# Smaller first loads in a one-layer language tower: the rotation's table and the weights of q, k and v are loaded behind the embedding gathers, and the mask's zeros are set on chip

## The chip, the cores and the metric

The kernel runs on the 8 cores of one Trainium2 chip. Each core takes 4 of the 32 sequences and works alone; nothing is exchanged between cores. The metric is the device time of the slowest core, in microseconds (us). TensorE is called PE here, VectorE DVE, ScalarE ACT, GpSimd POOL, and SP is the engine that only issues transfers.

## The reference, cut to what matters

The input is 32 sequences of 512 token ids. With C = 256, 16 heads of size 16 and float32 throughout:

```python
# embedding: three tables (5000 rows of 256, 10000 of 64, 10000 of 16), each with its own projection to 256
h = sum over the tables i of where(id in bucket i, t_i[id - lo_i] @ w_i, 0)
# attention
x = layernorm(h)
q, k, v = x @ wq.T + bq, x @ wk.T + bk, x @ wv.T + bv     # in 16 heads
q, k = rope(q), rope(k)                                    # cos and sin of position, halves of a head
att = softmax(where(causal, q @ k.T / 4, -inf))
h = h + (att @ v) @ wp.T + bp
# feed-forward with a token shift
x = layernorm(h); x_prev = x shifted by one position
xr = mu_r * x + (1 - mu_r) * x_prev;  xk = mu_k * x + (1 - mu_k) * x_prev
h = h + sigmoid(xr @ W_r.T) * (relu(xk @ W_k.T)**2 @ W_v.T)
```

## The kernel before, in words

One core handles its 4 sequences ("batches" 0 to 3 below). A batch has four blocks of 128 tokens. The host lays the three tables into one table of 336 columns (256 + 64 + 16), and the three projections into one matrix of 336 rows, padded with zeros to 384, so that one gathered row times one matrix gives the embedding.

Every engine runs a fixed list of steps, written out by hand in `ORDER` (lines 62 to 136); a step is a name and a key (the batch, or for attention the group of four heads), and an engine waits only on semaphores inside a step. There is no planner at run time. If a step waits, everything behind it on its engine waits too.

What happens at the start of a core, where the change lies:

- **SP** (lines 382 to 390) issues the token ids, `cst` (line 385, 320 KB: the identity, three blocks of zeros and the triangular mask, side by side), and `wtok` in two parts (lines 386 and 387, 256 and 128 KB). Its list goes on with `loadqkv` (lines 303 to 306): the weights of q, k and v (768 KB), their biases (2 KB, on the same semaphore) and the rotation's table `rope` (512 KB). `loadrest` (line 309) waits for the fourth gather and then issues the seven remaining loads, 1 MB in all. The next items on SP are the stack copies `sh0.0` (line 340), which wait for the rotated q and k.
- **DVE** turns the ids into row numbers (`idx`), sets tiles to constants, then takes `wqkv` (line 870: the low part of the weights of q, k and v), `s10` (line 815: layer norm statistics of the first half of batch 0), `cast` (lines 851 to 862: small bf16 copies of identity and mask), `s11` (the second half), and later the rotation (line 902).
- **POOL** issues the gathers (line 989), one for each block of 128 tokens: the four of batch 0, then a memset of the stack of q (`qset`), then two of batch 1 (each waits until PE has transposed the block that it overwrites), then the layer norm's reciprocal root (`p10`).
- **PE** runs 20 idle matmuls, then `E0`, `E1` (line 478: transposes of gathered blocks), `h0` (line 489: the embedding product of two blocks in three chunks of 128 rows of `wtok`), `E3`, `E2`, `h1`, the transposes `x0`, `x1` of the normalised h, and the products `R0`, `I0` of q and k (line 511).
- **ACT** runs `E0`, `E1` (line 639: copies out of PSUM), `wqkv` (line 735: the rounded part of the weights of q, k and v), `h0` (line 647: h out of PSUM), `E3`, `E2`, `n10` (line 731: the normalisation), `h1`, and so on.

The heads' q and k are then copied into stacks for a split-precision product (line 340), the row maxima follow (`M`, lines 426 and 834), then the exponentials (`U`), the product with v (`V`), and the feed-forward part, batch after batch with parts of neighbouring batches between them. DVE adds the mask to the maxima tiles from `cst[:, 1:, :]`, 512 columns of which the first 384 are the zeros.

All loads and copies that SP issues share one DMA queue (q1 in the profile); POOL's gathers have another (q0). Both run on the same 16 DMA engines.

Of the kernel before, what the change touches and what calls it, by code (L numbers as in the profile page):

```python
# [6 lines left out]
ALU = mybir.AluOpType  # L7
# [9 lines left out]
P = 128  # L17
# [7 lines left out]
HG = 4  # L25
# [4 lines left out]
EC = (EW + P - 1) // P  # L30
ROWS = 25000
# [116 lines left out]
def count_results():  # L148

    slot, place, turn = {}, {}, {}  # L150
    seen = dict.fromkeys(SLOTS, 0)
    for u in ORDER["pe"]:
        if len(u) == 3:
# [13 lines left out]
def tower(nc, ids, table, w_tok, w_qkv, b_qk, w_p, b_v, b_p, w_r, w_k, w_v, mu, cos_sin, consts, out):  # L167
    with ExitStack() as ctx:
# [68 lines left out]
        ids_in, tok_in, cst_in, qkv_in, rope_in, rest_in = (sem(f"{x}_in") for x in ("ids", "tok", "cst", "qkv", "rope", "rest"))  # L237
# [60 lines left out]


        def sync_part(sp, item, key):  # L300
            b = G = key
            g = G % NG
            if item == "loadqkv":
                sp.dma_start(stage, w_qkv.rearrange("(k p) c -> p k c", p=P)).then_inc(qkv_in, 16)
                sp.dma_start(bqk[:], b_qk).then_inc(qkv_in, 16)
                sp.dma_start(rope[:], cos_sin).then_inc(rope_in, 16)
            elif item == "loadrest":
# [12 lines left out]
            elif item[:2] in ("sh", "sl"):  # L320

                c, part = int(item[2]), int(item[1] == "l")
                if b == 0:
                    sp.wait_ge(stack_set, 2)
                if part == 0:
                    sp.wait_ge(qk_hi_done, KC * b + c + 1)
                else:
                    sp.wait_ge(qk_lo_done, KC * b + c + 1)

                if b > 0:  # L330
                    last = NG * (b - 1) + 2 * c + 1
                    sp.wait_ge(filled, max(place(f"M{k}", last) for k in range(NM)))
                    sp.wait_ge(filled, max(place(f"U{k}", last) for k in range(NE)))
                src = (qk_hi, qk_lo)[part]
                for k in range(3):
                    for s, (stack, of) in enumerate(((qs, Q_PART[k]), (ks, K_PART[k]))):
                        if of != part:
                            continue
                        for j in range(2):
                            sp.dma_start(stack[2 * k + j:P:8, HG * c:HG * c + HG, :].bitcast(F32),  # L340
                                         src[R64 * s:R64 * s + R64, c, j, :].bitcast(F32)).then_inc((hi_in, lo_in)[part][c], 16)
# [56 lines left out]
        def tensor_part(pe, item, key, *_):  # L398
            b = G = key
            g = G % NG  # L400
            if item[0] == "M":
# [3 lines left out]
                if k == 0:  # L405
                    if G == 0:
                        pe.wait_ge(cast_done, 1)
# [62 lines left out]
            elif item[0] == "E":  # L470
                tb = int(item[1])
                slot_free(pe, item, key)
                if b == 0:
                    pe.wait_ge(cst_in, 16)
# [603 lines left out]
```

## Time and profile before

| what | value |
|---|---|
| time, median of 3 runs | 299.12 us (298.47 to 299.37) |
| the profiled execution's own time | 296.25 us |
| its span, slowest core (core 0) | 294.5 us; the 8 cores: 290.5 to 294.5 us |
| busy share of the span: PE, DVE, ACT, POOL | 87%, 72%, 59%, 57% |
| chain that ended last: PE, DVE, DMA, ACT, POOL, SP's queue | 44%, 14%, 14%, 9%, 6%, 5% |
| of the chain, the gathers of embedding rows | 4% |
| HBM read by a core | 7.42 MB |

The span is the time from a core's first to its last instruction in one profiled execution; the execution's own time holds what lies around it. "Busy" counts the time in which an engine worked on at least one instruction. The chain is followed back from the last instruction, at each step to what released it. "Us to landing" is the time from the start of a transfer's issue to its last piece's arrival. The page's 40 slices show PE little busy in the first two slices (15 us), with the DMA engines busy 6 to 9 tenths there.

### The profile page before, as it was taken

What the parts mean: (1) busy time and instruction counts of PE and PEld (TensorE: products, weight loads), DVE (VectorE), ACT (ScalarE), POOL (GpSimd) and SP (SyncE); (2) the same over time, 40 slices, a digit from 0 to 9 for tenths busy, and PEclk for the clock granted to TensorE, in tenths of its full rate; (3) what the DMA queues carried; (4) which work ended last, traced back from release to release, by engine and by line L of the source; (5) the groups of instructions that cost most, each with busy time, mean ns of one, the idle gap of its engine ahead of it and who ended that gap; (6) DMA issues with size and microseconds to landing.
All of it is one profiled execution on the core that took longest, in us unless ns stands there. A gap on an engine that the chain in (4) does not pass through costs nothing.

```text
span 294.5 us, 5957 instructions; the slowest of 8 cores (290.5 to 294.5 us)
## 1 busy us (share of the span) xinstructions
PE 255.5 (87%) x2018; PEld 170.6 (58%) x2018; DVE 211.2 (72%) x531; ACT 173.5 (59%) x276; POOL 167.4 (57%) x211
## 2 busy tenths in 40 slices
PE   7077799898988989998899999998799998888884
PEld 3055578565444445466665686663547655557873
DVE  6026376899977866887788879977776977366774
ACT  1035356437385486466689765758736687875671
POOL 4624456955638627353787488276754884657310
PEclk9759999999999978999999999999669999999799
DMA  6987569731019325222411341251242121000013
GB/s 125 196 84 179 44 73 216 122 102 52 4 39 186 85 56 182 60 55 68 152 28 40 126 125 60 73 179 46 60 138 75 31 87 40 2 2 0 2 36 107
DMA packets 19571, 24.58 MB, mean 83 GB/s; under 512 B 6837, under 2 KB 10806, under 8 KB 19542
## 3 DMA queue, kind: packets, MB, share of 16 engines
q1 hardware_dynamic: 18774, 21.46, 25.9%
q0 software_dynamic: 768, 2.75, 9.5%
q8 instruction: 16, 0.26, 0.4%
q14 instruction: 13, 0.11, 0.1%
HBM read 7.42 MB, written 2.20 MB: 33 GB/s over the span
## 4 chain that ended last, share of the span: by engine, by line
PE 44%; DVE 14%; DMA 14%; ACT 9%; issue 6%; POOL 6%; SPq 5%; ACTq 0%; DVEq 0%; POOLq 0%
PE ps_pv L457 6%; SPq L340 5%; PE ps_L L566 4%; DMA emb<-in_table,row_id 4%; DMA qs<-qk_lo 4%; PE ps_L L511 4%; ACT probs L620 3%; DVE rot L902 3%; DMA inv_rows<-inv_dram 3%; DVE ps_B L834 2%; PE ps_A L489 2%; DMA inv_dram<-inv_sums 2%; PE ps_C L443 2%; PE ps_B L426 2%; POOL ln_rstd L1001 2%
## 5 line engine op out<-in xcount | busy, mean ns | idle before, releaser
L981 POOL TENSOR_SCALAR_AFFINE_SELECT probs<-probs 128x512 f32<-128x512 f32 x64 | 40.5, 647 | 44.6 <-ACT probs L620 44.5
L457 PE MATMUL ps_pv<-probs,vx 128*17 128x128 f32 (+3 forms) x512 | 46.0, 456 | 1.2 <-POOL probs L981 0.7
L620 ACT ACTIVATE probs<-ps_C 128x1024 f32<-128x1024 f32 (+2 forms) x35 | 29.3, 837 | 8.0 <-PE ps_C L443 7.8
L620 ACT ACTIVATE probs<-ps_B 128x1024 f32<-128x1024 f32 (+2 forms) x32 | 28.6, 893 | 8.3 <-PE ps_B L443 8.3
L620 ACT ACTIVATE probs<-ps_A 128x1024 f32<-128x1024 f32 (+2 forms) x29 | 26.4, 911 | 10.0 <-PE ps_A L443 9.9
L834 DVE CUSTOM_DVE_ANT_0 ps_A<-ps_A,cst 128x512 f32<-128x512 f32 (+1 forms) x46 | 28.1, 653 | 4.5 <-PE ps_A L426 4.5
L834 DVE CUSTOM_DVE_ANT_0 ps_C<-ps_C,cst 128x512 f32<-128x512 f32 (+1 forms) x44 | 26.9, 653 | 4.5 <-PE ps_C L426 4.4
L834 DVE CUSTOM_DVE_ANT_0 ps_B<-ps_B,cst 128x384 f32<-128x384 f32 (+1 forms) x38 | 22.9, 644 | 6.0 <-PE ps_B L426 5.9
L989 POOL DMA_INDIRECT emb<-in_table,row_id x16 | 16.0, 1001 | 17.1 <-PE ps_L L478 4.9
L457 PEld LDWEIGHTS ps_pv<-probs,vx 128*17 128x17 f32 x512 | 10.1, 96 | 17.3 <-issue 7.9
L805 POOL TENSOR_TENSOR mix_lo<-mix_k,mix_hi 128x512 fp32r<-128x512 f32 x9 | 11.6, 1290 | 11.9 <-ACT mix_hi L692 5.9
L443 PE MATMUL ps_C<-qs,ks 64*128 64x128 f32 (+3 forms) x90 | 15.9, 387 | 2.4 <-ACT probs L620 2.1
L834 DVE DVE_READ_ACCUMULATOR2_ANT rowmax<- 128x1 f32 x128 | 17.8, 139 | 0.0
L902 DVE SCALAR_TENSOR_TENSOR rot<-ps_L,bqk,rope 128x512 f32<-128x512 f32 x22 | 15.5, 744 | 3.2 <-PE ps_L L511 2.6
L765 POOL TENSOR_TENSOR qk_lo<-rot,qk_hi 128x1024 fp32r<-128x1024 f32 x6 | 14.2, 2372 | 4.5 <-ACT qk_hi L669 4.5
L627 ACT ACTIVATE y_raw<-ps_pv 128x512 f32<-128x512 f32 x16 | 9.5, 596 | 11.7 <-PE ps_pv L457 11.7
L426 PE MATMUL ps_B<-ks,qs 62*128 62x128 f32 (+3 forms) x94 | 15.0, 364 | 0.5 <-DMA qs<-qk_lo 0.5
L426 PE MATMUL ps_A<-ks,qs 62*128 62x512 f32 (+3 forms) x86 | 14.6, 372 | 0.9 <-DMA qs<-qk_lo 0.6
L443 PE MATMUL ps_A<-qs,ks 64*128 64x256 f32 (+3 forms) x82 | 13.1, 364 | 1.9 <-DVE rowmax L834 0.8
L443 PE MATMUL ps_B<-qs,ks 64*128 64x256 f32 (+3 forms) x84 | 14.0, 368 | 0.5 <-DVE rowmax L834 0.5
L426 PE MATMUL ps_C<-ks,qs 62*128 62x256 f32 (+3 forms) x76 | 13.9, 398 | 0.5 <-DVE rowmax L834 0.5
L443 PEld LDWEIGHTS ps_C<-qs,ks 64*128 64x128 f32 x90 | 8.5, 203 | 9.4 <-issue 4.2
(361 smaller groups left out, 693.0 us busy)
## 6 DMA issues: line engine op xcount, KB each, us to landing
qs<-qk_hi SPq DMA_DIRECT2D x32, 128.0 KB, 2.6
ks<-qk_hi SPq DMA_DIRECT2D x32, 128.0 KB, 2.6
ks<-qk_lo SPq DMA_DIRECT2D x16, 128.0 KB, 2.6
qs<-qk_lo SPq DMA_DIRECT2D x16, 128.0 KB, 2.6
y<-y_raw SPq DMA_DIRECT2D x48, 32.0 KB
inv_rows<-inv_dram SPq DMA_DIRECT2D x12, 128.0 KB
out_h<-gate SPq DMA_DIRECT2D x6, 256.0 KB, 2.2
probs<-in_w_qkv SPq DMA_DIRECT2D x1, 768.0 KB, 6.7
```

What stands on the lines that cost most here:

```text
L340: sp.dma_start(stack[2 * k + j:P:8, HG * c:HG * c + HG, :].bitcast(F32), src[R64 * s:R64 * s + R64, c, j, :].bitcast(F32)).then_inc((hi_in ...
L426: mm = pe.matmul(tiles[e][:, j, :], qs[R64 * e:R64 * e + KQK, hp, P * tb:P * tb + P], ks[R64 * e:R64 * e + KQK, hp, 0:width], start=not se ...
L443: mm = pe.matmul(bank(item, key, e)[:, width * j:width * j + width], ks[rows, hp, P * sbk:P * sbk + P], qs[rows, hp, P * sbk:T], start=(j ...
L457: mm = pe.matmul(ps_pv[32 * hd:32 * hd + D + 1, P * sbk:T], vx[par][:, sbk, HG * g + hd, :], probs[sbk][:, hd % 2, hd // 2, :], start=(sbk ...
L511: mm = pe.matmul(bank(item, key), w[:, k, col:col + P], x[:, k, :], start=(m == 0), stop=(m == len(products) - 1))
L566: mm = pe.matmul(bank(item, key)[:, C * j:C * j + C], x[:, k, P * tb:P * tb + P], w[:, k, :], start=(m == 0), stop=(m == len(products) - 1))
L620: act.activation(to, src, ACT.Exp, scale=SCALE).then_inc(emptied[SLOT[item, key]], 1)
L765: engine.tensor_tensor(qk_lo[:, c], rot[0][:], qk_hi[:, c].bitcast(F32), ALU.subtract).then_inc(qk_lo_done, 1)
L834: dve.tensor_tensor_reduce(out=src, in0=src, in1=mask[:, T - width:T], scale=1.0, scalar=LOWEST, op0=ALU.add, op1=ALU.max, accum_out=rowma ...
L902: dve.scalar_tensor_tensor(out=rot[m][:, j, :], in0=bank(item, key), scalar=bqk[:, 2 * c + j:2 * c + j + 1], in1=rope[:, m, :], op0=ALU.ad ...
L981: pool.affine_select(out=diag, in_=diag, compare_op=ALU.is_ge, fill=0.0, base=0, pattern=[[0, HG], [1, P]], channel_multiplier=-1).then_in ...
L989: pool.indirect_dma_start(out=emb[:, tb, 0:EW], out_offset=None, in_=table, in_offset=bass.IndirectOffsetOnAxis(ap=row_id[:, TB * b + tb:T ...
```

## The change

Five edits act on what runs. The identity and the mask become two loads of 64 KB each, with a semaphore for each; the identity stays second in SP's order. The second load of `wtok` brings only the 80 rows that are there (80 KB), and the embedding product's third chunk is cut to 80 rows on both operands. `loadqkv` waits for the second gather before it issues the weights and biases of q, k and v. A new step `loadrope`, between `loadqkv` and `loadrest`, waits for the fourth gather and issues the rotation's table and the mask. The `cast` step on DVE waits for both the identity and the mask, and sets the mask's zeros with a memset of 384 columns; PE's first maximum waits for all casts. The lists of PE, DVE, ACT and POOL are as before. The stack copies and the normalisation move into functions of their own (`stack_copies`, `normalise`), and a filler item for PE and a branch for DVE are added that no list uses.

```diff
+EL = EW - (EC - 1) * P
 ORDER = {
     "sp": (
-        "loadqkv.0 loadrest.0 sh0.0 sl0.0 neg.0 sh1.0 mh.0 ml.0 sl1.0 mh.1 ml.1 yo.0 mh.2 ml.2 sh0.1 sl0.1 mh.3 yo.1 "
+        "loadqkv.0 loadrope.0 loadrest.0 sh0.0 sl0.0 neg.0 sh1.0 mh.0 ml.0 sl1.0 mh.1 ml.1 yo.0 mh.2 ml.2 sh0.1 sl0.1 "
...
+        def stack_copies(engine, c, part, b, halves):
+            if b == 0:
+                engine.wait_ge(stack_set, 2)
+            engine.wait_ge((qk_hi_done, qk_lo_done)[part], KC * b + c + 1)
...
             if item == "loadqkv":
+
+                sp.wait_ge(gathered[1], 16)
                 sp.dma_start(stage, w_qkv.rearrange("(k p) c -> p k c", p=P)).then_inc(qkv_in, 16)
                 sp.dma_start(bqk[:], b_qk).then_inc(qkv_in, 16)
+            elif item == "loadrope":
+                sp.wait_ge(gathered[TB - 1], 16)
                 sp.dma_start(rope[:], cos_sin).then_inc(rope_in, 16)
+                sp.dma_start(cst[:, TB, :], consts[:, 1, :]).then_inc(tri_in, 16)
             elif item == "loadrest":
 
                 sp.wait_ge(gathered[TB - 1], 16)
...
             sp.dma_start(ids_sb[:], ids).then_inc(ids_in, 16)
-            sp.dma_start(cst[:], consts).then_inc(cst_in, 16)
+            sp.dma_start(cst[:, 0, :], consts[:, 0, :]).then_inc(eye_in, 16)
             sp.dma_start(wtok[:, 0:EC - 1, :], w_tok[0:(EC - 1) * P, :].rearrange("(k p) c -> p k c", p=P)).then_inc(tok_in, 16)
-            sp.dma_start(wtok[:, EC - 1, :], w_tok[(EC - 1) * P:EC * P, :]).then_inc(tok_in, 16)
+            sp.dma_start(wtok[0:EL, EC - 1, :], w_tok[(EC - 1) * P:EW, :]).then_inc(tok_in, 16)
...
                     if G == 0:
-                        pe.wait_ge(cast_done, 1)
+                        pe.wait_ge(cast_done, 2)
...
                     for c in range(EC):
-                        mm = pe.matmul(bank(item, key)[:, C * j:C * j + C], embT[:, tb, c, :], wtok[:, c, :],
+                        n = P if c < EC - 1 else EL
+                        mm = pe.matmul(bank(item, key)[:, C * j:C * j + C], embT[0:n, tb, c, :], wtok[0:n, c, :],
                                        start=(c == 0), stop=(c == EC - 1))
...
             elif item == "cast":
 
-                dve.wait_ge(cst_in, 16)
+                dve.wait_ge(eye_in, 16)
+                dve.wait_ge(tri_in, 16)
+                dve.memset(cst[:, 1:TB, :], 0.0)
                 dve.memset(mbf[:], 0.0).then_inc(cast_done, 1)
...
-    w_tok = np.concatenate([arr("L0_tok_w0"), arr("L0_tok_w1"), arr("L0_tok_w2"), np.zeros((EC * P - EW, C), f)], axis=0)
+    w_tok = np.concatenate([arr("L0_tok_w0"), arr("L0_tok_w1"), arr("L0_tok_w2")], axis=0)
...
-    consts = np.stack([np.eye(P, dtype=f)] + [np.zeros((P, P), f)] * (TB - 1) + [np.triu(np.full((P, P), MASKED, f), 1)], axis=1)
+    consts = np.stack([np.eye(P, dtype=f), np.triu(np.full((P, P), MASKED, f), 1)], axis=1)
```

## Rows read from the trace of the kernel before

**Rows 1.** Chain of waits, core 0, 0 to 60 us: start, us, what.
```profile
5.06 11.86 DMA emb<-in_table,row_id
...
17.92 4.13 PE ps_A L489 x12
...
47.65 6.04 DMA qs<-qk_lo
```

**Rows 2.** Spans and granted clock of the cores, two of eight.
```profile
core 3: 290.5 us, clock 0.958
...
core 6: 292.4 us, clock 0.958
```

**Rows 3.** Timeline of PE, first embedding product of batch 1: core 3, then core 6.
```profile
35.06 2.82 PE L489 MATMUL ps_B<-wtok,embT 128*128 128x256 f32 x12
...
37.16 1.09 PE L489 MATMUL ps_B<-wtok,embT 128*128 128x256 f32 x4
```

**Rows 4.** Timeline of ACT, core 0, 0 to 60 us: start, us, what, idle before.
```profile
18.35 1.47 ACT L735 ACTIVATE wqkv_hi<-probs 128x1536 fp32r<-128x1536 f32 x1
22.08 0.60 ACT L647 ACTIVATE h<-ps_A 128x512 f32<-128x512 f32 x1 [2.25 <-PE ps_A L489]
```

**Rows 5.** Timeline of DVE, core 0, 0 to 60 us.
```profile
19.86 1.76 DVE L870 TENSOR_TENSOR wqkv_lo<-probs,wqkv_hi 128x1536 fp32r<-128x1536 f32 x1 [12.35 <-ACT wqkv_hi L735]
22.71 0.75 DVE L815 BATCH_NORM_STATS2 ln_stats<-h 128x6 f32<-128x256 f32 x2 [1.09 <-ACT h L647]
...
27.15 0.75 DVE L815 BATCH_NORM_STATS2 ln_stats<-h 128x6 f32<-128x256 f32 x2 [1.25 <-ACT h L647]
```

**Rows 6.** Timeline of POOL, core 0, 0 to 60 us (six gathers start before 20 us).
```profile
3.55 1.21 POOL L989 DMA_INDIRECT emb<-in_table,row_id  x1 [3.04 <-DVE row_id L848]
...
7.56 0.94 POOL L989 DMA_INDIRECT emb<-in_table,row_id  x1 [0.30 <-issue]
8.50 3.53 POOL L993 MEMSET qs<- 128x4096 f32 x1
...
18.20 0.95 POOL L989 DMA_INDIRECT emb<-in_table,row_id  x1 [1.84 <-PE ps_L L478]
```

**Rows 7.** Line 989's landings: issues at 3.55, 7.56, 18.20; last, core 5's at 29.60.
```profile
DMA to landing us min/median/max: 10.6/10.6/10.6
...
DMA to landing us min/median/max: 13.5/13.5/13.5
...
DMA to landing us min/median/max: 7.4/7.4/7.4
...
DMA to landing us min/median/max: 3.7/3.7/3.7
```

**Rows 8.** DMA issues, 0 to 60 us: count, KB each, us to landing.
```profile
rope<-in_cos_sin SPq DMA_DIRECT2D x1, 512.0 KB, 16.3
...
ids_sb<-in_ids SPq DMA_DIRECT2D x1, 8.0 KB, 2.0
bqk<-in_b_qk SPq DMA_DIRECT2D x1, 2.0 KB, 10.7
```

**Rows 9.** Timeline of SP, core 0.
```profile
3.69 1.29 SPq L306 DMA_DIRECT2D rope<-in_cos_sin  x1
...
40.36 1.30 SPq L340 DMA_DIRECT2D qs<-qk_hi  x2
```

**Rows 10.** DMA queues: q1 in 6:9, 9:12, 12:15; then all, and q0, in 40.36:44.
```profile
q1 hardware_dynamic: 455, 0.76, 98.4%
...
q1 hardware_dynamic: 218, 0.49, 59.8%
...
q1 hardware_dynamic: 29, 0.10, 28.7%
...
DMA packets 49, 0.18 MB, mean 49 GB/s; under 512 B 16, under 2 KB 16, under 8 KB 49
...
q0 software_dynamic: 49, 0.18, 63.1%
```

More of the change, by code:

```diff
@@ L152, in count_results @@
     for u in ORDER["pe"]:
-        if len(u) == 3:
+        if len(u) == 3 and u[2] in SLOTS:
             unit = u[:2]
@@ L297, in bank @@
             return ps[SLOT[step, key]][:, e, :]
+        def stack_copies(engine, c, part, b, halves):
+            if b == 0:
+                engine.wait_ge(stack_set, 2)
+            engine.wait_ge((qk_hi_done, qk_lo_done)[part], KC * b + c + 1)
+            if b > 0:
+                last = NG * (b - 1) + 2 * c + 1
+                engine.wait_ge(filled, max(place(f"M{k}", last) for k in range(NM)))
+                engine.wait_ge(filled, max(place(f"U{k}", last) for k in range(NE)))
+            src = (qk_hi, qk_lo)[part]
+            for k in range(3):
+                for s, (stack, of) in enumerate(((qs, Q_PART[k]), (ks, K_PART[k]))):
+                    if of != part:
+                        continue
+                    for j in halves:
+                        engine.dma_start(stack[2 * k + j:P:8, HG * c:HG * c + HG, :].bitcast(F32),
+                                         src[R64 * s:R64 * s + R64, c, j, :].bitcast(F32)).then_inc((hi_in, lo_in)[part][c], 16)
         def sync_part(sp, item, key):
@@ L320, in sync_part @@
             elif item[:2] in ("sh", "sl"):
[L322 to L341, printed above, removed]
+                stack_copies(sp, int(item[2]), int(item[1] == "l"), b, (0, 1))
             elif item in ("mh", "ml"):
@@ L396, in slot_free, with tensor_part @@
                 pe.wait_ge(emptied[SLOT[unit]], v)
-        def tensor_part(pe, item, key, *_):
+        def tensor_part(pe, item, key, how=""):
             b = G = key
@@ L579, in tensor_part @@
                 mm.then_inc(filled, 1)
+            elif item[:4] == "fill":
+                if key > 0:
+                    pe.wait_ge(y_out, key)
+                for _ in range(int(how)):
+                    pe.matmul(ps_pv[:].rearrange("p (k t) -> p k t", t=P), warm[:], warm[:].unsqueeze(1).to_broadcast([P, TB, P]),
+                              start=True, stop=True, skip_group_check=True)
             elif item == "warm":
@@ L600, in _, with normalise @@
                 tensor_part(pe, *unit)
+        def normalise(engine, item, b):
+            j, u = int(item[1]) - 1, int(item[2])
+            x, to = (h, xn) if j == 0 else (h1[own(b)], gate[own(b)])
+            engine.wait_ge(ln_shift[j], TB * b + 2 * u + 2)
+            if b > 0 and j == 0:
+                engine.wait_ge(filled, place(f"x{u}", b - 1))
+            elif turn(b) > 0:
+                engine.wait_ge(stored, 32 * b)
+            for tb in (2 * u, 2 * u + 1):
+                shift, rstd = (ln[j][name][:, tb:tb + 1] for name in ("shift", "rstd"))
+                if engine is nc.scalar:
+                    step = engine.activation(to[:, tb, :], x[:, tb, :], ACT.Identity, bias=shift, scale=rstd)
+                else:
+                    step = engine.tensor_scalar(to[:, tb, :], x[:, tb, :], rstd, shift, ALU.mult, ALU.add)
+                step.then_inc(ln_out[j][u], 1)
         def scalar_part(act, item, key):
@@ L721, in scalar_part @@
             elif item[0] == "n":
-                j, u = int(item[1]) - 1, int(item[2])
-                x, to = (h, xn) if j == 0 else (h1[own(b)], gate[own(b)])
-                act.wait_ge(ln_shift[j], TB * b + 2 * u + 2)
-                if b > 0 and j == 0:
-                    act.wait_ge(filled, place(f"x{u}", b - 1))
-                elif turn(b) > 0:
-                    act.wait_ge(stored, 32 * b)
-                for tb in (2 * u, 2 * u + 1):
-                    act.activation(to[:, tb, :], x[:, tb, :], ACT.Identity, bias=ln[j]["shift"][:, tb:tb + 1],
-                                   scale=ln[j]["rstd"][:, tb:tb + 1]).then_inc(ln_out[j][u], 1)
+                normalise(act, item, key)
             elif item == "wqkv":
@@ L879, in vector_part @@
                 dve.tensor_scalar(mu_less[:], muc[:], -1.0, None, ALU.add).then_inc(mu_set, 1)
+            elif item[0] == "n" and item[1] in "12":
+                normalise(dve, item, b)
             elif item[0] == "s" and item[1] in "12":
```

5 lines of the change are left out of this document (3 added, 2 removed), and 8 rows, old and new, of the table ORDER.

## The prediction

> **What bounds the kernel now.** I read the chain of waits first. It opens with the gathers of embedding rows: the chain sits on them from 5.06 to 16.92 us, then goes through the first embedding product, the two layer norms of batch 0, the q/k products, the rotation and the stack copies, and the first maximum tile starts only at 53.8 us, when a copy issued at 47.65 has landed [rows 1]. So the first 54 us are one serial chain, and each step of it is late because the one before is. The order of every engine is written out by hand, so a shift of the start should travel to the end. The other cores show that: the embedding product of batch 1 starts on core 3 at 35.06 and on core 6 at 37.16, 2.1 us apart, and their spans are 290.5 and 292.4, 1.9 apart [rows 2, 3]. I take 1 us for 1 us.
>
> Next the timelines of ScalarE and VectorE around the head of the chain. The weights of q, k and v sit on the chain's two engines, ahead of the chain's own steps: ScalarE rounds them (1.47 us at 18.35) before it copies h out (22.08) [rows 4], and VectorE takes the rest of the rounding (1.76 us at 19.86) before it starts the layer norm (22.71) [rows 5]. Both were free to do it: their last piece, the 2 KB of biases on the same semaphore, is issued just ahead of the rotation's table (3.69) and lands 10.7 us later, by 14.4 [rows 8, 9]. VectorE then idles 1.09 us for h [rows 5]. So the weights are early now, and the gathers late.
>
> Then the transfers. The first gather is issued at 3.55 and lands at 14.15, the fourth at 7.56 and lands at 21.1, the sixth (two of batch 1 follow directly) at 18.20 and lands at 25.6 [rows 6, 7]. From the first to the sixth landing that is 11.45 / 5 = 2.3 us each. While they run the two DMA queues share badly: the loads' queue (q1) moves 0.76 MB in 6 to 9 us, 253 GB/s, 0.49 MB in 9 to 12, 163 GB/s, but only 0.10 MB in 12 to 15, 33 GB/s, although the rotation's table (issued 3.69) is under way until 20.0 [rows 8 to 10].
>
> **The change part by part.** The loads ahead of and beside the first gathers fall from 2.03 MB to 0.41 MB (64 KB of identity, 256 and 80 KB of embedding weights). What this gives the gathers: the first lands between 3.7 us (core 5's at 29.60, with nothing around it) and 10.6 us (as now) after its issue [rows 7]; a gather with one just ahead of it takes 7.4. All cores gather at this moment, so I take 5: 8.5 us. At 2.3 each the second lands at 10.8, the fourth at 15.4. POOL's next two gathers wait for the memset that ends at 12.03 [rows 6] and for transposes that can now run at 8.5 and 10.8, so they are queued by 14.2, before the fourth is in: the stream has no gap, and the sixth lands at 20.0 instead of 25.6.
>
> The weights (0.79 MB) are issued by SP when the second gather is in, at 10.8. The first load of all, 8 KB, lands 2.0 us after its issue [rows 8], so their bytes can move from about 12.4. By how much do they move beside the stream? The nearest rows for a load *issued into* running gathers are the stack copies: the first is issued at 40.36, and up to 44 us all 49 packets that move are the gathers' (q0), none q1's [rows 9, 10]. The nearest for a load that was queued before them: the 33 GB/s. So by 20.0 between 0 and 0.25 MB are in, and the remaining 0.54 to 0.79 MB take 2.1 to 3.1 us at 253 GB/s: the weights land at 22.1 to 23.1. I take 22.0, since the stream thins out on most DMA engines before its last landing.
>
> What hangs on it: ScalarE's rounding is third in its order, ahead of the copy of h, and VectorE's is ahead of the layer norm. The norm starts 1.51 + 1.76 = 3.3 us after the weights land [rows 4, 5], at 25.3, where it started at 22.71: **+2.6 us**. Break-even is a landing at 22.71 - 3.3 = 19.4. Behind the blocked ScalarE stand the copy of h and the copies for the second half, so that half moves with it (27.15 is 4.44 behind 22.71 today [rows 5]). The earlier gathers gain nothing of their own: h will lie finished in PSUM.
>
> The rotation's table (512 KB) and the mask (64 KB) are issued when the fourth gather is in, 15.4 to 17.2, and queue behind the weights: 0.59 MB at 253 GB/s is 2.3 us, in at about 24.4. The rotation reads the table after the first q/k product, which moves with the rest: free. The mask is awaited by the casts on VectorE, between the two norms; the casts (23.75 to 25.90) leave 1.25 us before the second norm [rows 5]. They would start at 26.4, so the mask has 2 us to spare. The new memset of 384 columns stands among them; POOL's of 4096 columns took 3.53 us [rows 6], a like share of that is 0.33, and between none and twice that much it stays inside the 1.25: nothing, and 0.33 if that cover were gone. The seven remaining loads queue behind the mask; SP then has nothing to issue until the stack copies at 40.36 [rows 9], so they cost nothing, nor does SP's longer wait.
>
> The third chunk of each embedding product now has 80 rows instead of 128; its columns stay 256. The trace shows no such pair; the bounds are no gain and a third of the 4.13 us of the first product [rows 1], 1.4. I take none: that product ends by 16, six microseconds before ScalarE can read it. The PE's wait for all casts (2 instead of 1) is passed long before the first maximum. The functions moved out and the new filler item are in no order that runs.
>
> Sum on the profiled execution: span 294.5, 296.25 with what lies around it; + 2.6 = 298.9. The runs' median, 299.12, lies 2.87 above that execution, so the forecast is 299.12 + 2.6 = **301.7 us**. With a landing at 20.7 to 24.5 (the first gather 3.7 to 7.4 after issue) it is 300.4 to 304.2.
>
> A rule that speaks against this sum: the Trainium skill, "DMA: Bandwidth & Descriptors", section "Queues, rings and completion order", says that each DMA engine takes turns between its queues, a packet at a time. By it the weights would not be held; the window from 40.36 to 44 us, without one packet of q1, disagrees, and that from 9 to 12 us agrees [rows 10]. What it would give is the first rival.
>
> **The rivals.** (1) *The weights flow beside the gathers.* At the 163 GB/s of 9 to 12 us, 0.79 MB take 4.9 us from 12.4: landing 17.3, 2.1 before break-even, **297.0 us**. For it: that window, and the biases were in by 13.9 with two gathers under way. Against it: those bytes had been queued before the first gather packet moved, and in the next window the same queue fell to 33 GB/s. This is the rule above.
> (2) *It cancels.* The gathers, alone on the engines, run at 2.0 us each and let the weights through in between: the sixth lands at 18.5, the weights soon behind it, 18.5 to 20.3, **299.1**. For it: today's 2.3 holds some loads. Against it: from the fourth landing to the sixth, 21.1 to 25.6, with the loads all but gone, it is still 2.25 each.
> (3) *The mask decides.* If the table and the mask move at 33 GB/s or so after the weights, the casts wait on VectorE, and the second norm with them. It decides from a mask later than 29.75 - 2.5 = 27.2 us; at 29 it costs 1.8 more, **303.5**. For it: the table needed 16.3 us today [rows 8]. Against it: no gather is issued between the sixth and the norm, so the queue should be free from 20.
>
> **How the numbers follow.** Forecast 0.52, rival 1 0.20, rival 2 0.18, rival 3 0.10. A difference under 0.3%, 0.9 us, can't be told from none here. Slower by more: 0.49 of the forecast, 0.03 of rival 2, 0.09 of rival 3, 0.61. Faster: 0.18 of rival 1, 0.03 of rival 2, 0.21. The rest, 0.18, is no difference. The range goes from rival 1's 297.0 to 304.3; the forecast's own is 300.4 to 304.2.
>
> **What would show it.** In the changed profile: the first gather lands near 8.5, the sixth near 20; q1 moves almost nothing between 12.4 and 20; ScalarE's rounding of the weights starts at 22.0 after a wait for their DMA, and h waits for it; the first norm starts at 25.3. A rounding that starts before 19.4 makes the forecast wrong, and so does a second norm that waits for the casts.

## The result, and the profile after

The changed kernel took 302.57 us (median of 4 runs, 301.61 to 304.43) beside 298.80 us of the kernel before, measured next to it (4 runs, 297.34 to 299.37): ratio 1.0168, 95% interval 1.0118 to 1.0219. It is slower, by 3.8 us by the medians and 5.0 by the ratio; forecast were 2.6 (301.7 us, own range 300.4 to 304.2). Run once more on another chip it was slower by 1.41% (0.97 to 1.85).

The spans rose on every core; the slowest is again core 0, and those that answer [rows 2] are the second and third line:

```profile
core 0: 299.9 us, clock 0.931
...
core 3: 295.3 us, clock 0.941
...
core 6: 296.5 us, clock 0.942
```

The chain of waits of the changed kernel, core 0 (start, us, what), beside [rows 1]:

```profile
4.69 8.52 DMA emb<-in_table,row_id
13.23 0.39 SPq L326
...
13.66 10.67 DMA bqk<-in_b_qk
...
24.36 1.48 ACT wqkv_hi L756
25.84 0.48 ACT h L678
26.32 0.77 ACT embT L670 x2
...
27.23 5.47 PE ps_L L496 x12
```

Where the chain went from the gathers straight into the first embedding product, it now goes from the second gather to SP's issue of the weights, waits 10.67 us until the last piece of the weights and biases is in (the two loads count on one semaphore, and the view names the later one, the 2 KB of biases), and goes on through ScalarE's rounding. The embedding product of the first half is in no line of it; the second half's (line 496, twelve matmuls) is, at nearly twice its earlier duration.

VectorE's timeline, core 0 (start, us, what, in brackets the idle time before it and what ended it), beside [rows 5]:

```profile
25.87 1.76 DVE L893 TENSOR_TENSOR wqkv_lo<-probs,wqkv_hi 128x1536 fp32r<-128x1536 f32 x1 [18.73 <-ACT wqkv_hi L756]
27.55 0.74 DVE L836 BATCH_NORM_STATS2 ln_stats<-h 128x6 f32<-128x256 f32 x2
...
28.60 0.38 DVE L874 MEMSET cst<- 128x384 f32 x1
...
33.35 0.75 DVE L836 BATCH_NORM_STATS2 ln_stats<-h 128x6 f32<-128x256 f32 x2 [2.26 <-ACT h L678]
```

VectorE idles 18.73 us for the weights, and the first norm comes at 27.55 instead of 22.71. The casts follow without a wait on this core: the mask had landed 0.3 us before. The second norm is 5.80 us behind the first, not 4.44.

TensorE's timeline, core 0: the second embedding product of the first batch in the kernel before, then both of that batch in the changed kernel:

```profile
23.58 2.83 PE L489 MATMUL ps_L<-wtok,embT 128*128 128x256 f32 x12 [0.89 <-ACT embT L639]
...
14.01 5.33 PE L496 MATMUL ps_A<-wtok,embT 128*128 128x256 f32 x12
...
27.23 5.46 PE L496 MATMUL ps_L<-wtok,embT 128*128 128x256 f32 x12 [7.08 <-ACT embT L670]
```

The first lies finished in PSUM from 19.3 to 25.74. The second follows 7.08 us of idleness and takes 5.46 us, where it took 2.83 in the kernel before. The granted clock is 0.50 of full speed, the 1.2 GHz level, in the stretch just ahead of it and in that in which it starts (windows of 3 us; behind the window's length the fields are the busy time of PE, its weight loads, DVE, ACT and POOL, the granted clock, the DMA share, GB/s):

```profile
21.00:24.00 3.00, 0.00 (x0) 0.00 (x0) 0.00 (x0) 0.00 (x0) 0.00 (x0) 0.82 0.93 197
24.00:27.00 3.00, 0.00 (x0) 0.00 (x0) 1.13 (x1) 2.65 (x4) 0.00 (x0) 0.50 0.88 260
27.00:30.00 3.00, 2.77 (x7) 2.27 (x8) 2.86 (x11) 0.08 (x1) 1.15 (x3) 0.50 0.62 202
```

One table for all runs stands here. R0 is the first q/k product, M0 the first maximum tile on VectorE, and h1 below is the embedding product of the second half. The table has the means over the eight cores' timelines, in us, of the profiled execution: ScalarE's rounding of the weights, first norm, first cast of the mask, second norm, R0, first rotated result, M0; then the time against the kernel before, with its interval. The run with held gathers was profiled while one die was slower than the other, so its row is read only up to the second norm.

| kernel | rounding | norm 1 | casts | norm 2 | R0 | rot | M0 | time, % |
|---|---|---|---|---|---|---|---|---|
| before | 17.3 | 21.9 | 23.3 | 27.0 | 33.2 | 35.2 | 54.8 | |
| changed | 22.6 | 25.8 | 28.3 | 31.5 | 37.7 | 40.3 | 59.9 | +1.68 (1.18 to 2.19) |
| changed, again | 20.6 | 23.8 | 27.7 | 29.7 | 36.0 | 38.1 | 58.3 | +1.41 (0.97 to 1.85) |
| no wait for the weights | 15.1 | 20.0 | 26.8 | 28.6 | 35.6 | 38.2 | 58.4 | +1.06 (0.74 to 1.39) |
| wait for the weights alone | 23.6 | 26.8 | 28.1 | 32.1 | 38.3 | 40.6 | 59.9 | +1.91 (1.46 to 2.36) |
| that, with filling | 24.0 | 27.2 | 28.5 | 32.1 | 38.4 | 40.2 | 59.7 | +1.71 (1.20 to 2.23) |
| no holds | 15.9 | 20.3 | 22.1 | 25.5 | 31.7 | 33.7 | 54.2 | +0.04 (-0.30 to 0.37) |
| small loads alone | 17.0 | 21.9 | 23.6 | 26.8 | 33.4 | 35.2 | 55.4 | +0.34 (0.02 to 0.65) |
| held gathers | 19.6 | 22.8 | 24.6 | 28.0 | | | | +0.44 (0.04 to 0.85) |
| changed, with filling | 22.0 | 25.2 | 28.7 | 30.9 | 37.5 | 39.6 | 60.0 | +1.17 (0.45 to 1.89) |
| first late order | 27.1 | 17.6 | 33.3 | 23.7 | 32.7 | 35.6 | 58.0 | +0.51 (0.12 to 0.91) |
| second late order | 24.0 | 16.2 | 31.8 | 23.4 | 31.2 | 34.1 | 59.2 | +2.08 (1.54 to 2.61) |
| that, with filling | 23.8 | 16.0 | 31.8 | 23.4 | 31.9 | 34.0 | 57.7 | +1.24 (0.81 to 1.67) |
| no holds, filled and reordered | 14.8 | 18.1 | 19.8 | 25.3 | 31.5 | 33.5 | 54.0 | +0.39 (0.04 to 0.75) |

For the changed kernel the differences to before add up like this: the first norm +3.8, from there to the second norm +0.7, to R0 nothing, from R0 to the rotation +0.6, to M0 nothing: +5.1, beside the +5.0 of the time.

### The profile page after: what moved, and what is told of

It is laid out like the page before. It is cut to its first block, busy times and chain, and to the rows that moved or that the text cites. A ratio compares the mean times of both kernels' runs of the same rounds, so it can differ in the third digit from the quotient of the medians.

```text
span 299.9 us, 5960 instructions; the slowest of 8 cores (295.3 to 299.9 us)
## 1 busy us (share of the span) xinstructions
PE 262.0 (87%) x2018; PEld 174.9 (58%) x2018; DVE 212.0 (71%) x532; ACT 173.5 (58%) x276; POOL 167.4 (56%) x211
## 2 busy tenths in 40 slices
DMA packets 19667, 24.33 MB, mean 81 GB/s; under 512 B 6853, under 2 KB 11030, under 8 KB 19638
## 4 chain that ended last, share of the span: by engine, by line
PE 54%; DVE 13%; ACT 11%; DMA 9%; issue 7%; POOL 5%; SPq 0%; ACTq 0%; DVEq 0%; POOLq 0%
PE ps_pv L463 8%; PE ps_L L518 5%; PE ps_L L573 5%; PE ps_L L496 4%; ACT probs L651 4%; DMA bqk<-in_b_qk 4%; DMA emb<-in_table,row_id 3%; DVE rot L927 3%; DVE ps_B L855 3%; PE ps_L L531 3%; PE ps_C L449 2%; PE ps_C L432 2%; PE ps_B L449 2%; PE ps_A L432 2%; PE ps_B L432 2%
## 5 line engine op out<-in xcount | busy, mean ns | idle before, releaser
L651 ACT ACTIVATE probs<-ps_B 128x1024 f32<-128x1024 f32 (+2 forms) x32 | 28.5, 892 | 7.8 <-PE ps_B L449 7.8
L651 ACT ACTIVATE probs<-ps_A 128x1024 f32<-128x1024 f32 (+2 forms) x29 | 26.4, 910 | 9.9 <-PE ps_A L449 9.8
L855 DVE CUSTOM_DVE_ANT_0 ps_A<-ps_A,cst 128x512 f32<-128x512 f32 (+1 forms) x46 | 28.1, 652 | 4.0 <-PE ps_A L432 4.0
L463 PEld LDWEIGHTS ps_pv<-probs,vx 128*17 128x17 f32 x512 | 10.2, 96 | 17.1 <-issue 8.5
L496 PE MATMUL ps_L<-wtok,embT 128*128 128x256 f32 (+1 forms) x36 | 11.1, 470 | 7.1 <-ACT embT L670 7.1
L658 ACT ACTIVATE y_raw<-ps_pv 128x512 f32<-128x512 f32 x16 | 9.5, 596 | 11.2 <-PE ps_pv L463 11.1
L893 DVE TENSOR_TENSOR wqkv_lo<-probs,wqkv_hi 128x1536 fp32r<-128x1536 f32 x1 | 1.8, 1757 | 18.7 <-ACT wqkv_hi L756 18.7
L432 PE MATMUL ps_B<-ks,qs 62*128 62x128 f32 (+3 forms) x94 | 14.8, 360 | 0.0
L1024 POOL TENSOR_SCALAR ln_var<-ln_mv 128x2 f32<-128x2 f32 x16 | 4.5, 282 | 18.3 <-DVE ln_mv L839 17.1
```

Source lines behind the costliest of these rows:

```text
L432: mm = pe.matmul(tiles[e][:, j, :], qs[R64 * e:R64 * e + KQK, hp, P * tb:P * tb + P], ks[R64 * e:R64 * e + KQK, hp, 0:width], start=not se ...
L463: mm = pe.matmul(ps_pv[32 * hd:32 * hd + D + 1, P * sbk:T], vx[par][:, sbk, HG * g + hd, :], probs[sbk][:, hd % 2, hd // 2, :], start=(sbk ...
L496: mm = pe.matmul(bank(item, key)[:, C * j:C * j + C], embT[0:n, tb, c, :], wtok[0:n, c, :], start=(c == 0), stop=(c == EC - 1))
L651: act.activation(to, src, ACT.Exp, scale=SCALE).then_inc(emptied[SLOT[item, key]], 1)
L855: dve.tensor_tensor_reduce(out=src, in0=src, in1=mask[:, T - width:T], scale=1.0, scalar=LOWEST, op0=ALU.add, op1=ALU.max, accum_out=rowma ...
```

## The experiments

The first theory was that of the prediction: the wait for the second gather puts the weights into a solid stream of gathers, and as ScalarE and VectorE take them up ahead of the first norm, everything is late. Added to it after the result: TensorE then idles and falls to the low clock. The rivals were that the smaller loads or the late mask cost the time, that the weights take as long whatever the gathers do, and that the clock's loss is covered.

### The wait for the weights taken away

```diff
             if item == "loadqkv":
-                sp.wait_ge(gathered[1], 16)
                 sp.dma_start(stage, w_qkv...
```

> The changed kernel without the wait of the weights' loads for the second gather; the smaller loads, the late rotation table and the mask by memset all stay. Theory 1 (the place behind the second gather is what costs): the weights share their time with the loads of the norm's gain and with only the first gather, so they land by about 14 on core 0 instead of 24.3, ScalarE's rounding of them is over before the first norm needs the engine, the first norm on VectorE (s10, 27.5 in the changed kernel) comes at 20 to 22.5, the product h1 follows the residue within a few us and runs at about 2.8 us instead of 5.5; total 296 to 299. Rival (the small loads or the late mask cost the time, not the weights' place): s10 stays at 26 or later, or the mask's casts hold the second norm, total 301 or more.

Both theories get half. The first norm came at 20.0 and h1 ran at 2.83 us on all cores, as the first said; but the time was 1.06% above the kernel before, and of the 5.8 us that the first norm gained only 1.5 are left at M0. VectorE's timeline of this run, core 0, shows where they went:

```profile
19.20 0.75 DVE L835 BATCH_NORM_STATS2 ln_stats<-h 128x6 f32<-128x256 f32 x2 [1.41 <-ACT h L677]
...
25.96 0.38 DVE L873 MEMSET cst<- 128x384 f32 x1 [5.71 <-DMA cst<-in_consts]
...
28.47 0.75 DVE L835 BATCH_NORM_STATS2 ln_stats<-h 128x6 f32<-128x256 f32 x2
```

VectorE stands 5.71 us at the mask, whose load waits for the fourth gather and lands at 25.75. The casts are ahead of the second norm in VectorE's order, so that norm comes at 28.47 however early the first was. From here on the second theory: two holds in series, the weights' and the mask's, of which each hides the other.

### Both holds taken away

The wait is gone, and the triangle of the mask is issued behind the embedding weights:

```diff
+            sp.dma_start(cst[:, TB, :], consts[:, 1, :]).then_inc(tri_in, 16)
             for item, key in ORDER["sp"]:
 ...
-                sp.wait_ge(gathered[1], 16)
 ...
             elif item == "loadrope":
                 sp.wait_ge(gathered[TB - 1], 16)
                 sp.dma_start(rope[:], cos_sin).then_inc(rope_in, 16)
-                sp.dma_start(cst[:, TB, :], consts[:, 1, :]).then_inc(tri_in, 16)
```

> The changed kernel with both holds of its loads gone: the weights go without the wait for the second gather, and the triangle of the mask is loaded ahead of them; only the rotation table still waits for the sixth gather. Taking the first hold away alone left the first M0 on VectorE at 58.4 (mean of the cores; 54.8 in the kernel before, 59.9 in the changed one), with the mask's casts at 26.8, waiting for the triangle. Theory 2 (two holds in series, each hiding the other): the casts start right behind the first norm at 21 to 22, the second norm (s11) comes at 23.5 to 25.5 instead of 28.6, M0 at 52 to 55, total 0.6 per cent slower to 0.7 per cent faster than the kernel before. Rival (what costs lies in the small loads, or further down, in the stack copies): M0 stays at 57 or later, total 0.8 per cent slower or more.

(In the code the rotation's table waits for the fourth gather, not the sixth.) Measured +0.04% (-0.30 to 0.37): all of the loss is gone. VectorE's timeline, core 0:

```profile
20.76 0.75 DVE L835 BATCH_NORM_STATS2 ln_stats<-h 128x6 f32<-128x256 f32 x2 [0.61 <-ACT h L677]
...
21.82 0.38 DVE L873 MEMSET cst<- 128x384 f32 x1
...
25.32 0.75 DVE L835 BATCH_NORM_STATS2 ln_stats<-h 128x6 f32<-128x256 f32 x2 [1.00 <-ACT h L677]
```

The memset starts at 21.82 without a wait for the mask, and the second norm is 4.56 us behind the first. The smaller loads, the memset and the later rotation's table are still in this kernel; together they cost nothing that can be told from none here.

### The wait for the weights alone

The kernel before with one edit; the mask and the table are early, the loads large:

```diff
+                sp.dma_start(rope[:], cos_sin).then_inc(rope_in, 16)
+                sp.wait_ge(gathered[1], 16)
                 sp.dma_start(stage, w_qkv...
                 sp.dma_start(bqk[:], b_qk).then_inc(qkv_in, 16)
-                sp.dma_start(rope[:], cos_sin).then_inc(rope_in, 16)
```

> The kernel before with one part of the change alone: the loads of the weights of q, k and v and of bqk wait for the second gather; the rotation table goes ahead of them, the other loads stay large and in their places, so that the mask is in early. Theory 2: the weights land at 22 to 25 on core 0, s10 at 25 to 28, h1 runs cold at 5.5 us, s11 at 30.5 to 32.5; total 1.0 to 1.8 per cent slower than before, as much as the whole change, since this hold alone reaches the end. Rival (only both together cost): s11 below 29, total within 0.5 per cent of before.

Measured +1.91% (1.46 to 2.36), first norm 26.8, second 32.1, M0 59.9: this one wait is enough for the whole loss of the changed kernel. VectorE's timeline, core 0, has the second norm 5.81 us behind the first:

```profile
27.23 0.74 DVE L816 BATCH_NORM_STATS2 ln_stats<-h 128x6 f32<-128x256 f32 x2
...
33.04 0.75 DVE L816 BATCH_NORM_STATS2 ln_stats<-h 128x6 f32<-128x256 f32 x2 [2.63 <-ACT h L648]
```

The weights' wait and the mask's don't add: +1.91 and +1.06 alone, and together +1.68 and +1.41, so the two cost no more than the dearer one.

### The smaller loads alone

Like the run without holds, and the rotation's table is loaded early too:

```diff
             elif item == "loadrope":
-                sp.wait_ge(gathered[TB - 1], 16)
```

> The smaller loads and the memset alone: as the run without holds, and the rotation table too is loaded early, right behind bqk, as in the kernel before. What remains of the change is the identity and the triangle without the zeros between them, 80 rows of the last embedding weight instead of 128, and the memset on VectorE. Theory 2: first gather at 8.5 to 10 on core 0 instead of 14.2, s10 at 19 to 21.5, total within 0.5 per cent of before or faster by up to 0.8 per cent; against the run without holds it shows what the late rotation table is worth (expected 0 to 1 us). Rival (the small loads cost): 0.8 per cent slower or more.

Measured +0.34% (0.02 to 0.65): no gain, against what was expected as possible, and at most 2 us lost. Against the run without holds, whose interval overlaps, the time tells little, but with the table early the first norm is 1.5 us later than with the table behind the gathers (21.9 and 20.3): in these two profiles the table's later place helps the front rather than costing anything.

### Fewer gathers in front of the weights

The two gathers of the second batch are held until the weights are in:

```diff
                 else:
                     pool.wait_ge(filled, place(f"E{tb}", b - 1))
+                if b == 1 and tb == 0:
+                    pool.wait_ge(qkv_in, 16 * NQKV)
```

> The changed kernel with the two gathers of the second batch held until the weights have landed, so that four gathers stand in front of the weights' bytes instead of six. Theory 1 (a solid stream of gathers holds the other queue): the weights land at 18 to 20.5 on core 0 instead of 24.3, s10 moves by 2 to 4 us to the front, total 299 to 301. Rival (the loads take their time whatever the gathers do): they land at 22 to 24.5, s10 at 26 or later, total 302 to 303.5, and the second batch is late on top.

The weights landed on core 0 at 19.8 instead of 24.3, the rounding came at 19.6 instead of 22.6 (means), the casts at 24.6 instead of 28.3, and the time fell to +0.44% (0.04 to 0.85). The changed kernel's second profile, below, has its rounding at 20.6, so a single profile says little by its landing alone. But on the eight cores the biases landed 7.3 us behind their issue in the mean here (5.8 to 8.3), and 10.0 (8.4 to 11.8) and 8.9 (7.8 to 10.2) in the two profiles of the changed kernel. So the gathers delay the loads, the mask's too, and this run doesn't part the two waits.

How they do it, the queues of the changed kernel show (packets, MB, share of the 16 engines). On core 0, where the weights are issued at 13.23, the first two lines are from 15.2 to 17.5 us, more than the 2.0 us of the first load behind that issue, and the next two from 18 to 21:

```profile
q0 software_dynamic: 45, 0.16, 83.1%
q1 hardware_dynamic: 1, 0.00, 0.3%
...
q1 hardware_dynamic: 210, 0.52, 73.3%
q0 software_dynamic: 25, 0.08, 27.2%
```

On core 1, where they are issued at 11.16, from 13.2 to 15.2 and from 15.2 to 17.5:

```profile
q0 software_dynamic: 34, 0.11, 76.5%
q1 hardware_dynamic: 28, 0.09, 24.6%
...
q1 hardware_dynamic: 188, 0.49, 75.2%
q0 software_dynamic: 14, 0.03, 8.3%
```

At first the loads get little or nothing beside the gathers: on core 0 their first packet starts 4.2 us behind the issue, on core 1 2.8 us. Then they move most of what is moved, although on both cores the sixth gather is still to land, at 26.91 and 24.34. Why they start later on core 0 no run shows. By the Trainium skill, "DMA: Bandwidth & Descriptors", section "Queues, rings and completion order", each DMA engine goes round its queues a packet at a time. Core 0's 45 packets to 1 disagree with a fair turn for the loads, core 1's 34 to 28 are near one, and the later rows favour the loads.

### TensorE kept busy ahead of h1

Twenty matmuls of no use between E2 and h1, in the changed kernel:

```diff
-E3.0@L E2.0@B h1.0@L E1.1@A
+E3.0@L E2.0@B fill.0@20 h1.0@L E1.1@A
```

> The changed kernel with twenty matmuls of no use between the products E2/E3 and h1 of the first batch, in TensorE's idle stretch of some 6 us (19.7 to 27.2 on core 0); nothing else is changed. Theory of the clock: h1's twelve matmuls take about 2.8 us instead of 5.46, and the first pairs of the rotation run at the short time too (0.6 us each instead of 1.05); the total falls by 1.0 to 2.0 us, to 300.5 to 301.6. Rival (the clock's loss is hidden behind ScalarE and VectorE): h1 is shorter but the first mask on VectorE (M0, 61.85) does not move, total within 0.5 of 302.6.

h1 took 2.83 us on six of the eight cores, but M0 stayed where it was (60.0), and the time's interval (0.45 to 1.89) holds the changed kernel's. VectorE's timeline, core 0, shows the cover:

```profile
23.04 0.74 DVE L836 BATCH_NORM_STATS2 ln_stats<-h 128x6 f32<-128x256 f32 x2
...
26.85 0.38 DVE L874 MEMSET cst<- 128x384 f32 x1 [2.79 <-DMA cst<-in_consts]
...
29.37 0.75 DVE L836 BATCH_NORM_STATS2 ln_stats<-h 128x6 f32<-128x256 f32 x2
```

h1 was in at 25.6, but the second norm waited for the casts, and these for the mask. So the same filling was put into the kernel that has the weights' wait alone, where the mask is early:

> The kernel before with the hold of the weights alone (as in the run of that name) and, in addition, the twenty matmuls of no use between E2/E3 and h1 that did nothing for the changed kernel. There the mask's casts waited for their load and covered h1; here the mask is in early and the casts are over at about 30. Theory of the clock (the fall to the low level is on the path where nothing covers it): h1 runs at 2.83 us instead of 5.0, s11 comes 4.0 to 4.6 behind s10 instead of 5.3 (means of the cores), M0 at 57.5 to 59 instead of 59.9, total 0.9 to 1.5 per cent slower than before instead of 1.9. Rival (the clock costs nothing here either): s11 and M0 as far behind s10 as without the filling (5.3 and 33.1), total 1.6 to 2.2 per cent slower.

On three cores (0, 2 and 5) h1 ran at 2.83 us, and the second norm was 4.43 us behind the first; without the filling, and h1 at 5.46, it was 5.81 on core 0 (shown above). VectorE's timeline, core 0:

```profile
24.01 0.75 DVE L820 BATCH_NORM_STATS2 ln_stats<-h 128x6 f32<-128x256 f32 x2
28.44 0.75 DVE L820 BATCH_NORM_STATS2 ln_stats<-h 128x6 f32<-128x256 f32 x2 [1.25 <-ACT h L652]
```

That is a price of 1.4 us at the second norm for an h1 at the low clock that nothing covers. On the other five h1 took 4.5 to 5.5; on core 4 the weights came so late that the filling had ended 4.0 us ahead of it. The time, +1.71% (1.20 to 2.23) beside +1.91% (1.46 to 2.36), each against the kernel before on its own chip, can't tell 0.2% from nothing. What the clock costs in the changed kernel's time stays open; the +0.7 and +0.6 of the sum above are where it would lie. The +0.7 is no bound, as one core of the kernel before has its second norm 7.69 us behind the first, behind an h1 of 4.43 us.

### The orders written for late weights

If the loads' place costs only through what stands behind it in the orders, then taking up the weights later should free the norms. First, ScalarE's rounding and VectorE's lower half of the weights are put behind x0, the casts behind x1, the first v product behind I0:

```diff
 act: -E1.0 wqkv.0 h0.0 ... h1.0 x0.0 E1.1
      +E1.0 h0.0 ... h1.0 x0.0 wqkv.0 E1.1
 dve: -wqkv.0 s10.0 cast.0 s11.0 x0.0 x1.0 R0.0
      +s10.0 s11.0 x0.0 wqkv.0 x1.0 cast.0 R0.0
 pe:  -x0.0@C E0.1@A v0.0@C x1.0@L R0.0@B I0.0@L
      +x0.0@C E0.1@A x1.0@L R0.0@B I0.0@L v0.0@C
```

> The changed kernel with the work on the weights of q, k and v put later in the orders: ScalarE's rounding behind the first residue's pass-through, VectorE's lower half behind it too and the mask's casts behind the second norm, TensorE's first v product behind the first rotation. The loads stay behind the second gather. Theory 1 (the weights only cost because ScalarE and VectorE take them up ahead of the first norm): the first norm is gated by the gathers and the product alone, s10 at 21 to 23.5 on core 0 instead of 27.5, the rotation some 4 to 6 us earlier than 42.1 in its first result, total 296.5 to 299.5. Rival (the late landing as such costs, as the first products of q, k and v need the weights just as early): s10 earlier, but the first rotated result within 2 us of 42, total 301 or more.

The first norm came at 17.6, and the time fell to +0.51% (0.12 to 0.91), but not below the kernel before. Between second norm and R0 lay 9.0 us instead of 6.2: on core 0 x0's transposes stood behind E1.1, whose gather landed at 24.49, and the rounding (26.11) stood ahead of the second pass-through.

So x0 was put ahead of E1.1 on TensorE, E1.1's copy behind the second pass-through (n11) on ScalarE, and E0.1 behind I0; the rounding stays right behind x0's copy, and VectorE's order is that of the run before. Against the changed kernel:

```diff
 act: -h1.0 x0.0 E1.1 n11.0 x1.0 v0.0 E0.1
      +h1.0 x0.0 wqkv.0 n11.0 E1.1 x1.0 E0.1 v0.0
 pe:  -h1.0@L E1.1@A x0.0@C E0.1@A v0.0@C x1.0@L R0.0@B I0.0@L
      +h1.0@L x0.0@C E1.1@A x1.0@L R0.0@B I0.0@L E0.1@A v0.0@C
```

> The changed kernel with all its loads as they are, both holds included, and the orders of the engines written for the late weights: ScalarE rounds them behind h1 and x0 and ahead of the second norm's pass-through, VectorE takes their lower half and the mask's casts behind the first norms, TensorE does x0's transposes ahead of E1.1 and the first v product behind the first rotation. Theory 2 (the loads' place costs only through what stands behind it in the orders): weights land at 22 to 24.5, h1 is followed at once by s11 at 22 to 24.5, xn of the second half at 25 to 27, the first rotation product R0 at 28 to 31 on core 0 (33.3 in the kernel before, 39.5 in the changed one) if cold, M0 at 51 to 55; total 1.0 per cent faster to 0.2 per cent slower than the kernel before. Rival (M0 and the end are set by the stack copies beside the gathers, or later): M0 within 1 us of the kernel before or later, total 0.3 to 1 per cent slower than before, as with the first altered order.

R0 came 2.0 us ahead of the kernel before, and yet M0 4.4 behind it: +2.08% (1.54 to 2.61), the largest loss of all. The chain of waits of core 0 has the reason:

```profile
30.73 2.90 PE ps_B L518 x6
...
41.32 10.48 DMA emb<-in_table,row_id
```

E0.1's later place held the gather that may overwrite its block, and with it POOL's gathers behind that one: they were issued at 35.74, 37.00 and 38.50 (the first of these was at 31.50 in the kernel before), and a fourth at 41.32, among the stack copies (from 39.15); it landed 10.48 us later, and TensorE idled 3.48 us for it. The gathers are bunched on core 3 too, but there the last took 7.38 us, TensorE idled 0.39 us for it, and M0 was at 54.4. So the collision is read from the chain, but how much of the 4.4 us it makes no run isolates.

The same with thirteen matmuls of no use, where TensorE waits for ScalarE and VectorE:

```diff
-E1.1@A x1.0@L R0.0@B
+E1.1@A fill.0@6 x1.0@L fill.0@7 R0.0@B
```

> The same as the run before it, with thirteen matmuls of no use on TensorE: six behind E1.1 and seven behind x1's transposes, where TensorE waits for ScalarE and VectorE. Theory of the clock (here on the path, as no cast or load stands behind it): R0 and I0 take 0.63 us a pair instead of 1.05, in all 2.5 us less, so that M0 comes 1 to 2.5 us before that of the run without them and the total falls by 0.3 to 0.8 per cent. Rival (the filling delays x1's transposes or E1.1 as much as it gives, or the time is hidden as it was with twenty matmuls ahead of h1): M0 within 0.7 us, total within 0.3 per cent of it.

+1.24% (0.81 to 1.67) beside +2.08%, M0 1.6 us earlier, and R0's first result 2.1 us behind its start instead of 2.9, though R0 started 0.7 later. This agrees with the clock's theory, but the collision just told of is in both runs and varies by core, so it settles nothing.

The two ran beside the changed kernel itself:

> The changed kernel once more, unaltered, to stand beside the next two on one chip. Every theory: 1.2 to 2.2 per cent slower than the kernel before, first M0 on VectorE at 59 to 61 in the mean of the cores.

+1.41% (0.97 to 1.85), M0 58.3, 0.7 us under the lower bound that was given for it. In its profile the two holds have changed parts. VectorE's timeline, core 0:

```profile
23.19 0.75 DVE L836 BATCH_NORM_STATS2 ln_stats<-h 128x6 f32<-128x256 f32 x2
...
26.61 0.38 DVE L874 MEMSET cst<- 128x384 f32 x1 [2.38 <-DMA cst<-in_consts]
...
29.13 0.75 DVE L836 BATCH_NORM_STATS2 ln_stats<-h 128x6 f32<-128x256 f32 x2
```

The weights landed at 19.98 on this core instead of 24.33, and the first norm was 4.4 us earlier than in the first profile; but the casts waited 2.38 us for the mask, and the second norm came right behind them.

### A try at a faster kernel

No holds, six matmuls of no use between E0 and E1 (so that h0 runs at the high clock), and x0 ahead of E1.1:

```diff
-warm.0 E0.0@A E1.0@L ... h1.0@L E1.1@A x0.0@C E0.1@A
+warm.0 E0.0@A fill.0@6 E1.0@L ... h1.0@L x0.0@C E1.1@A E0.1@A
```

> The run without holds, with two changes of TensorE's order: six matmuls of no use behind the first embedding transposes (E0), in the 2.5 us in which TensorE waits for the second gather, so that h0's twelve matmuls run at about 2.8 us instead of 5.1; and the transposes of the first norm (x0) ahead of those of the second batch's second gather (E1.1), for which they waited. Expected by theory 2: h on ScalarE some 2 us earlier, s10 at 17.5 to 19, s11 at 22 to 24, M0 at 50 to 53; total 0.3 to 1.2 per cent faster than the kernel before. Rival (M0 is set by the stack copies and the gathers beside them, not by this chain): s10 as early, M0 within 1 us of the run without holds, no gain over it.

The first norm came at 18.1, 2.3 us earlier than in the run without holds, h1 then stood for the third and fourth gather and ran at the low clock on four cores (4.47 to 5.46 us), and M0 gained 0.2 us: +0.39% (0.04 to 0.75). No version here beats the kernel before; the one without holds equals it.

## Why the prediction was right, and where it was not

- **Sign and mechanism held.** The weights behind the second gather gate the first norm, through ScalarE's third and VectorE's fourth step; the wait alone is enough for the whole loss.
- **The landing's lag agrees by luck; the queue model behind it failed in part.** The weights were forecast to land 11.2 us after their issue (10.8 to 22.0) and did so in 11.1 on core 0 (13.23 to 24.33; 8.8 to 12.2 on the eight cores); the first norm came 3.2 us behind them, forecast 3.3. But the forecast kept the loads out until the stream of gathers ended, with q1 moving "almost nothing between 12.4 and 20". In that stretch q1 moved 0.35 MB on core 0 and 0.79 MB on core 1, and the weights were in 2.6 us ahead of the sixth gather on core 0, not 2.0 behind it: a start 4.2 us behind the issue instead of 9.2, and a flow of 6.9 us instead of 2 to 3, cancelled. The window on which it leaned [rows 10] opens at the copies' issue and is 3.6 us long; in the changed kernel the loads' first packet came 4.2 us (core 0) and 2.8 us (core 1) behind their issue, so that window said little of what follows. Rival 1's flow beside the gathers is thus partly true, but its landing 6.5 us behind the issue was reached on no core, and the slower time rules out rivals 1 and 2.
- **The first failed step is "the second lands at 10.8".** The first gather landed at 9.13 (forecast 8.5, close), the second at 13.21: 4.1 us apart, not the 2.3 that I had averaged over [rows 7]. It moved the issue of the weights from 10.8 to 13.2, and, as the lag came out as forecast, the first norm from 25.3 to 27.55 on core 0. The forecast was for core 0; in the mean of the cores the norm was 3.8 us late, which is 1.2 of the 2.4 us by which the forecast fell short (5.0 measured by the ratio, 2.6 forecast). The mean over [rows 7]'s landings is no bound for one interval: in the second profile the two were 3.0 apart. "The sixth lands near 20" failed as well: 26.9, and 24.3 to 26.2 on the other cores whose landing the trace has; from 18 us on this gather moved beside the loads.
- **The second is "the mask has 2 us to spare".** It landed at 28.32, not 24.4: it is issued behind the fourth gather, which landed at 18.2, not 15.4 (again the 2.3 us a gather), and came 10.1 us behind that gather, where I had 9.0. On core 0 it made the casts by 0.3 us; on four of the eight cores of the first profile (0.46 to 2.15 us) and all eight of the second (0.38 to 3.58) VectorE waited for it. In the first profile the second norm follows the casts directly on two cores only (3 and 6), and on the other six it waits for h1. In the second it follows the casts directly on seven of eight, which is the sign by which the forecast itself was to be wrong. So rival 3, at 0.10, was not a rival but a partner. Its condition, a mask later than 27.2, was put for a first norm at 25.3; with the norm at 23.2 a mask at 26.4 was late enough.
- **Left out: TensorE's clock.** I priced the embedding product at its duration in the kernel before. Behind 7 us of idleness h1 ran at the low level, 5.46 us for 2.83, and parts of R0 too; the +0.7 and +0.6 in the sum are where this would show.
- **"I take 1 us for 1 us"** held for the changed kernel (+5.1 at M0, +5.0 in the time; with the wait alone +5.1 and +5.7), but not in every run: the two late orders have M0 3.2 and 4.4 us late and the time by 1.5 and 6.2. Nor did it hold for a gain: the run without holds has its rotation 1.5 us earlier than before and M0 only 0.6, the last try 1.7 and 0.8, and neither is faster. The stretch from rotation to M0, 19.6 us in the kernel before and after, is 20.5 in both. That stretch is the stack copies beside the next gathers; that these take the gain back is argued from [rows 10] and the late orders, not shown by a run of its own.
- **The edits that were put at nothing** (memset, 80 rows, table) come to nothing together: the run that has all of them, and the smaller loads, is at +0.04%. The 80 rows gave no gain, as forecast: h1's twelve matmuls took 2.83 us on core 0 of the kernel before, with 128 rows in each chunk, and 2.83 on all cores without the wait for the weights, with 80 in the third.

## What to carry to other kernels

Before a load is moved behind another transfer, find who takes it up and where that step stands in its engine's order: here a load with 4 us to spare gated a norm that has nothing to do with it, because its rounding stood ahead of that norm's steps on both engines. Look at every load that is moved, and not at the latest alone, since two late loads ahead of one step can hide each other: with the wait for the weights taken away a loss of 1.06% was left, as the mask then decided. Where an engine is made to wait, count the next product at the slow clock as well, at the price in the trace, if nothing else covers it.

## What the runs showed of the hardware that I had not expected

- Loads issued into running gathers started late and then went first: on core 0 1 packet of theirs beside 45 of the gathers from 15.2 to 17.5 us, and 210 beside 25 from 18 to 21, with the sixth gather landing only at 26.91. With two gathers fewer in the stream the 2 KB of biases behind the weights landed 7.3 us after their issue in the mean, not 10.0 or 8.9.
- Cutting the third chunk of a product from 128 to 80 rows left its twelve matmuls at 2.83 us.
- The same twelve matmuls took 2.83 us, or 5.46 us after 7.08 us without work on TensorE, with the granted clock at 0.50 in that stretch. Where the filling ended 4.02 us ahead of h1 (core 4 of the weights' wait with filling) h1 still took 4.51 us.
- The landing of a 0.79 MB load in the same program varied from 19.98 to 24.33 us on core 0 between two executions (on two chips), and with it which of two waits set the second norm.
